# Last layer's scores by edge direction, a longer clock warm-up, and a new order of work in a fused four-layer kernel

**Profiler page.** How to read it: one execution, slowest core, us unless ns; L and a number is a source line. 1 busy time by engine, 2 the same in 40 slices (tenths; PEclk the granted TensorE clock), 3 DMA queues, 4 the chain that set the end, 5 groups by cost and what they waited for, 6 DMA issues and landing times.

```text
span 161.9 us, 4389 instructions; the slowest of 8 cores (160.2 to 161.9 us)
## 1 busy us (share of the span) xinstructions
PE 152.9 (94%) x1454; PEld 131.8 (81%) x1454; DVE 127.5 (79%) x478; ACT 117.7 (73%) x439; POOL 65.4 (40%) x126
## 2 busy tenths in 40 slices
PE   6999999999999999999999999899799999999983
PEld 5689999897989988898897767678678879898761
DVE  0558848688999999888788888867799678888872
ACT  3603979998887797768259999965999977833562
POOL 1213233648627445553352242152142043447940
PEclk9999999999999999999999999999999999999997
DMA  3999999500000000000000000000000000000002
GB/s 71 207 248 305 242 293 203 194 2 4 0 0 6 0 4 4 0 0 4 0 0 6 0 0 2 4 0 0 4 0 0 4 2 0 2 4 0 0 4 65
DMA packets 6461, 7.63 MB, mean 47 GB/s; under 512 B 547, under 2 KB 5464, under 8 KB 6440
## 3 DMA queue, kind: packets, MB, share of 16 engines
q1 hardware_dynamic: 6096, 7.14, 16.6%
q10 hardware_dynamic: 344, 0.22, 0.5%
HBM read 7.09 MB, written 0.26 MB: 45 GB/s over the span
## 4 chain that ended last, share of the span: by engine, by line
PE 79%; ACT 7%; DVE 6%; issue 3%; DMA 2%; POOL 1%; SPq 0%; DVEq 0%; POOLq 0%
PE bank L942 10%; PE bank L956 7%; ACT space L856 6%; PE bank L994 6%; PE bank L1009 5%; PE bank L1003 5%; PE bank L926 5%; PE bank L986 5%; PE bank L1020 5%; PE bank L961 4%; PE bank L920 3%; PE bank L1085 3%; PE bank L1147 3%; PE bank L1140 3%; PE bank L1077 2%
## 5 line engine op out<-in xcount | busy, mean ns | idle before, releaser
L641 POOL TENSOR_TENSOR rstd<-veps,half 128x1 f32<-128x1 f32 x24 | 13.2, 551 | 37.8 <-DVE veps L1252 29.7
L689 POOL TENSOR_TENSOR space<-space,frinv 128x256 f32<-128x256 f32 x32 | 19.3, 612 | 21.0 <-DVE frinv L1292 20.8
L802 ACT ACTIVATE space<-bank,fnegmax 128x128 f32<-128x128 f32 x64 | 22.8, 378 | 2.1 <-DVE fnegmax L1287 2.0
L856 ACT ACTIVATE space<-bank,negmax 128x128 f32<-128x128 f32 x64 | 23.0, 419 | 0.6 <-DVE negmax L1395 0.6
L827 ACT ACTIVATE mhid<-bank,col 128x128 f32<-128x128 f32 x48 | 13.8, 367 | 7.7 <-PE bank L956 7.6
L942 PE MATMUL bank<-mhT,w_qkv 128*128 128x128 f32 x128 | 17.0, 284 | 0.3 <-issue 0.2
L942 PEld LDWEIGHTS bank<-mhT,w_qkv 128*128 128x128 f32 x128 | 15.9, 200 | 0.9 <-DVE mhT L1265 0.5
L856 ACT ACTIVATION_READ_ACCUMULATOR space<-bank,negmax 128x1 f32 x64 | 16.5, 260 | 0.0
L956 PE MATMUL bank<-mhT,w_up 128*128 128x128 f32 x96 | 14.0, 281 | 0.3 <-DVE mhT L1265 0.3
L802 ACT ACTIVATION_READ_ACCUMULATOR space<-bank,fnegmax 128x1 f32 x64 | 13.9, 217 | 0.0
L1287 DVE TENSOR_REDUCE fnegmax<-bank 128x2 f32<-128x256 f32 x32 | 11.9, 414 | 1.9 <-PE bank L994 1.7
(11 more groups left out here) (184 smaller groups left out, 404.4 us busy)
## 6 DMA issues: line engine op xcount, KB each, us to landing
w_mod<-in_w_mod SPq DMA_DIRECT2D x1, 896.0 KB, 17.1
w_qkv<-in_w_qkv SPq DMA_DIRECT2D x1, 768.0 KB, 8.6
w_up<-in_w_up SPq DMA_DIRECT2D x1, 768.0 KB, 9.1
w_down<-in_w_down SPq DMA_DIRECT2D x1, 768.0 KB, 10.9
w_out<-in_L_cond_W_out SPq DMA_DIRECT2D x1, 512.0 KB, 14.4
w_l<-in_w_l SPq DMA_DIRECT2D x2, 256.0 KB, 8.7
w_raw<-in_w SPq DMA_DIRECT2D x1, 512.0 KB, 7.0
adj<-in_mask_BxSxSx_ik SPq DMA_DIRECT2D x1, 440.0 KB
```

The source lines that it names most:

```text
L641: pool.tensor_tensor(w[g].rstd[:, stat, 0:n], w[g].veps[:, stat, 0:n], half[:, 0:n], ALU.pow).then_inc(rstd_ready.of(g), 1)
L689: pool.tensor_tensor(p, p, wide(w[g].frinv[:, u, :], D), ALU.mult).then_inc(fnormed.of(g), 1)
L802: ins = act.activation(w[g].fprobs[:, u % NP, b, :], P.bank(("S", u))[:, tok(b)], ACT.Exp, bias=w[g].fnegmax[:, u, b:b + 1], accum_out=w[g ...
L856: ins = act.activation(w[g].probs[:, u % NP, i, :], P.bank(("A", u))[:, tok(i)], ACT.Exp, bias=w[g].negmax[:, u, i:i + 1], accum_out=w[g]. ...
```

**Timings so far.**

- median of 3 runs: 163.67 us (163.65 to 164.26)
- the profiled execution's own time: 163.63 us
- its span, slowest core (core 4): 161.9 us
- spans of cores 0 to 7: 161.9, 160.4, 160.7, 160.2, 161.9, 160.2, 161.5, 160.7 us
- start of the first L942 matmuls, cores 0 to 7: 8.14, 7.45, 7.83, 7.42, 8.47, 7.42, 8.13, 8.03 us
- length of the first eight L942 records, cores 0 to 7: 2.07, 1.16, 1.16, 1.16, 1.88, 1.16, 1.91, 1.16 us
- busy, core 4: PE, DVE, ACT, POOL: 152.9, 127.5, 117.7, 65.4 us
- busy POOL from 150 to 155 us, core 4: 4.56 of 5.00 us

**Task.**

```python
self_feat = vcq @ W_self.T + b_self
output = self_feat
for d in range(2):
    A = adj_f if d == 0 else jnp.swapaxes(adj_f, 1, 2)
    A = A[:, :, :20, :]
    cond, vb = A.sum(-1), A @ w_bias + b_bias
    qh = (self_feat @ Wq[d].T + bq[d]).reshape(B, N, 16, 8)
    kh = (self_feat[:, :20] @ Wk[d].T + bk[d]).reshape(B, 20, 16, 8)
    aff = jnp.einsum('bnhd,bmhd->bnhm', qh, kh) / np.sqrt(8)
    aff = jnp.where(cond[:, :, None, :] > 0, aff, NEG) + vb[:, :, None, :]
    w = jax.nn.softmax(aff, axis=-1)
    out_t = jnp.einsum('bnhm,bmf->bnhf', w, self_feat[:, :20])
    output = output + jnp.einsum('bnhf,hgf->bnhg', out_t, Wout[d]) + bout[d]
return exp_v + relu(output)
```

**Modification.** The scores of the last layer are computed by direction: for each of the two, one matmul with the identity puts the labels of 16 heads into 320 columns of one bank, and one matmul with all 128 rows of weights adds the scores. GpSimd spreads the keys of a direction over 16 heads (128 x 320) instead of 4 (128 x 80). VectorE clips 320 columns with one instruction instead of two of 160, and reads the limits by broadcast, so ScalarE's copy of them by head is gone. At the start 16 fills run instead of 12 and 2, and the two condition transposes stand behind them together; 4 fills instead of 3 stand ahead of the first LayerNorm's result. The four order strings and the dealt banks are new throughout (not shown).

```diff
@@ end_steps
-        both = [("S3", 2 * k), ("S3", 2 * k + 1)] if k < 2 else ...
+        both = [("S3", k)] if k < 2 else ...
@@ buffers
-            t.kbd = own("kbd", [D, n, 2, HS, NK3])
+            t.kbd = space[:, 6:8, :].rearrange("p s k -> p (s k)")[:, 0:2 * S4 * KS].rearrange("p (d a m) -> p d a m", d=2, m=NK3)
@@ GpSimd, block_keys
                     for d in range(2):
-                        kk = w[g].k3[:, d, b * NK3:(b + 1) * NK3].unsqueeze(1).to_broadcast([D, HS, NK3])
-                        ins = pool.tensor_tensor(w[g].kbd[:, b, d, :, :], kk, wide(head4[:, :], NK3), ALU.mult)
-                    ins.then_inc(kbd_ready.of(g), 1)
+                        kk = w[g].k3[:, d, :].unsqueeze(1).to_broadcast([D, S4 * HS, NK3])
+                        pool.tensor_tensor(w[g].kbd[:, d, :, :], kk, wide(head16[:, :], NK3), ALU.mult).then_inc(kbd_ready.of(g), 1)
@@ ScalarE, edges
-                        act.activation(ceiling[...], by_head, ACT.Copy).then_inc(ceiling_ready, 1)
@@ TensorE, front
-                            fill(P.bank("q_0"), 3)
+                            fill(P.bank("q_0"), 4)
@@ TensorE, last, u3 with k < 2
-                            for u in (2 * k, 2 * k + 1):
-                                label = edge0[...].unsqueeze(2).to_broadcast([D, 2, HS, NK3])
-                                pe.matmul(P.bank(("S3", u))[:, 0:2 * KS]..., ident[:, :], label, start=True, stop=False)
-                            for d in range(2):
-                                for u in (2 * k, 2 * k + 1):
-                                    ins = pe.matmul(P.bank(("S3", u))[:, d * KS:(d + 1) * KS], w[g].q3[strip(u), d, tok(0)],
-                                                    w[g].kbd[strip(u), 0, d, :, :]..., start=False, stop=(d == 1))
+                            label = edge0[:, 1, k, P.base * NK3:(P.base + 1) * NK3].unsqueeze(1).to_broadcast([D, S4 * HS, NK3])
+                            pe.matmul(scores[:, 0:S4 * KS].rearrange("p (a m) -> p a m", m=NK3), ident[:, :], label, start=True, stop=False)
+                            pe.wait_ge(*kbd_ready.nth(g, k))
+                            pe.matmul(scores[:, 0:S4 * KS], w[g].q3[:, k, tok(0)], flat(w[g].kbd[:, k, :, :]),
+                                      start=False, stop=True).then_inc(P.full_sem(("S3", k)), 1)
@@ TensorE, start
             pe.wait_ge(pool_setup, 2)
-            fill(ps[7], 12)
-            pe.wait_ge(cond_in, 16)
+            fill(ps[7], 16)
+            pe.wait_ge(silu_ready, 1)
             pe.transpose(ps[0][:, B:2 * B], cond_raw[:, :], ident[0:B, 0:B])
-            fill(ps[7], 2)
-            pe.wait_ge(silu_ready, 1)
             pe.transpose(ps[0][:, 0:B], cond[:, :], ident[0:B, 0:B]).then_inc(cols_turned, 1)
@@ VectorE, last, u3 with k < 2
-                            for u in (2 * k, 2 * k + 1):
-                                dve.scalar_tensor_tensor(dst, P.bank(("S3", u))[:, 0:2 * KS], NEG, cap, ALU.max, ALU.min)...
+                            cap = ceiling[:, P.base, k, :].unsqueeze(1).to_broadcast([D, S4 * HS, NK3])
+                            dve.scalar_tensor_tensor(w[g].p3[:, k, :, :], P.bank(("S3", k))[:, 0:S4 * KS]..., NEG, cap, ALU.max, ALU.min)...
```

More of the change, by code:

```diff
@@ L140, in end_steps @@
     for k in range(5):
-        both = [("S3", 2 * k), ("S3", 2 * k + 1)] if k < 2 else [("T3", k - 2)] if k < 4 else ["a3"]
+        both = [("S3", k)] if k < 2 else [("T3", k - 2)] if k < 4 else ["a3"]
         steps.append(Step("u3", k, (["vb"] if k == 0 else []) + both, (["vb"] if k == 0 else []) + both))
@@ L169 @@
     "PE": (
[L170 to L173, removed]
+        "BBeAAAeDBDABCeBAAeADAABDDDDCAeBeCDADDDAADDDADCAsADABCCDDDsAABADDAeCADCBeDADDADBDDDCDAsABDCBCsDDAABDA"
@@ L174 @@
+        "DACCDAAABDAMAMBCsBAMBAJCMJBBMMBJMsCCJMJBMBJJCBJMBJJCCCBCBMBJBCBCCJMJMJCMBeMCCBBJJBJBCCMCJBMJCJCBJCCJ"
+        "MJKKCKMJKKCJMSKSMKSLLMSLMKSLLKKSMSMSKLLLSVKVVSSLSLVLKVKLKVKLLLVSKVKKVLSVLLKVSKLVSKKVLSLKKTSSSTLLVTLT"
+        "TSSLUVTUSTVSUTUbUTTbUTUVUTbTbUVUVUTVbVUTUVTTUTVTTVUTUUTfUfTTUfcUcfUUfUUcddcdbcddbffbcfcddbcdfcd"
     ),
     "DVE": (
-        "AAsBsABDBDCDACBsBADADDACDADACDDDDDAACAABDBDDBDCABDAAABDAAADDDDDDACCDACBDADABeAACDDDDDBACeseADDeAABAs"
-        "DCeABDBMAACACMeBCCAMMBAJMBMsJeJBJMBJeMCMBJJBCBJCBMCBBJCJCMCJBCJBCBJJBMCJBCJeCBBJBCMMCCMCJJBCJMCBMJJJ"
@@ L178 @@
-        "CKMMKKCMJJSCKLSMSKLKKLKSKSMMSLLKMMVSLLKSSVLLVLKLVSKKLVKSKVSLVKLSVLKKVLSLVKSVLKLVSSLVLLSKKKLKSTTSLTSV"
-        "TLTSUTUVUSTSTbTUTUbVTVTUbVVTUUUbUUTVbVVTUVUTTTUVTTUffTUUfTUTTUUbfUcUbcfUUcdfdcfdccddcddfbcddbcf"
+        "ABsABsABCADBADAsDBABADCDDDAADDCDADAADDBDADCDADACABDCDDAeABDAACDDCADDeADDBCADACABDDDeABCCDBDsACBDADAA"
+        "eeADeDBAAAMCMBsAMMBBMAJeJCMeJMBCJsBJMBMJCJCBCBBJBCBJMCBJBJMCBCJCCCMJMJBBMBCJeBMCJBJBCMCCJCJBJMJJBCKC"
+        "CMMKMKKCJJJSKCLSMKSLKMLSLKKSLSKMMMVLSSLVKLLVLKLVKSKVKLSVLKLVSSKSLVLKVKLSKVSKLKLVSVSKLKVLLSSLKTSTTSVT"
@@ L180 @@
+        "LTLSSUVTUSUTTVbTTUUVbUUTbTTUVbUVUVUTVVUbVTUTTTUTTUVUTTTUffUUTfbUUUbcfUcfUcdfdcdfccddcddbfcfcbdd"
     ),
     "ACT": (
[L182 to L185, removed]
+        "ACCAADADBABBADAAABDsBDCDDDADDABADDDADDDDAABCCBAABeDDeAACBAsDDADCCAeDDCDDCADAADeDsBCADDDDBAeBADAsABAe"
@@ L186 @@
+        "AAAAsAeCDDBDBCeMAMCsCBJCMMJBMBJBCJJJMMBBBeJBJBCCCBMJBCBMMCCJJJMMMMBJCCJBJCMJBJJBBBBBCCCBKCCMMMCCJJCC"
+        "MJJCJKKCJLMLKMKLJMSSSSKKMLKSMLLKSLSKSLSKLSMVLKVVVSKKLKLSKVSLLKVLVLVSKLKLSKLKVLVVKKVVSKKLTSLLLLVSVTUT"
+        "USVVTSSSUTTTUTTSUTTVUUTTUUTUUVVUTUTSVbUbTTUUVVTTbVTUfTfTTcUcbUcUbUfUUUdffbccbbdfddffdcccddbdfcd"
     ),
     "POOL": (
-        "sAABBDCAsDAAsDsDsDCAACBBADDADDDDAAAADBBDBDAACsDCDBDBADADAADADACDBACCDDDADeDeDCADDABDBDDDAeeCCACBDCAe"
-        "DACBDAAMCAAAMABAAMeBMMMeBBJBJJBMJJMJJeCCBJBMeBCBBJCJCBBJCMCBJCBCCBCMJBJCCBBJJCCMMJJCMBCBMBMJJBJCKCJC"
@@ L190 @@
-        "JMCMJCJMSSLLMMSLKMLSLKMKKLKMLKSSKKMKKVSLKLLVLVVSSSKLVSLSKVLKSSVLLKSKVKLKKSLVVVLKSLKKKLLSKSVLVLTTTTLT"
-        "TSTSSUTSUSTVTUTVUUUUUUVbUUbTUVbTUTbUUTTTUVVUUUVUUUUUTVTTdVTVVfffTTTccbfbcfbcddfbffccfbddcdccddd"
+        "AsAABAsCBDDBDDAADDAAsABACADDAsDADADDCCDDCAABDDDBABCsAADADDDABAeDeCBDDDAACDeDBDADBBBAeDDAACCADeACAAAC"
+        "DDADADDAeBCeMBBACeMMBBBMBMBMJCCBJsMJMCCCCMeJBJJBCMJJBCBJMJBBJJCJCMCJCBBBMMJCBBBBCMMJCJCJCCJJBBCKCCKK"
+        "CKMJKMJMKCJMJJKSSKLLSSKSLKLMMSLLMSMMLVVSVKLSLVLSKKKSSVLKKKVLVVKLLSLKLKKLSSKLVLSSKLVSLKVSVVSLVLLKTTTT"
@@ L192 @@
+        "SSTTSLSUUUVUUTbTbUTVUVUUVbVVTVVTTTVTUTVTbUbUUUUUTUTUUUUUffTUTTTfTbbfUfdTcccbcddbfccfddccdfdfcdd"
     ),
@@ L194 @@
 BANK_OF = (
[L195 to L198, removed]
+    "0234567102435102570415360741543715247352142713264157603415762034536401562371452630527630154201756017"
+    "6450321745031452140673456073450276143502137105461075461237045037641502376451032746510372465103246751"
+    "3204651327604237562340526341025741560236173052176405217634017623504762315047365271635021741764132765"
+    "47216032713546201354762013546720317420635174206351740263571406253"
 )
@@ L408, in build @@
         keep = sb("keep", [D, B, 2, NK3])
-        nbias = sb("nbias", [D, B, 2, NK3])
-        ceiling = sb("ceiling", [D, B, 2 * HS * NK3])
+        ceiling = sb("ceiling", [D, B, 2, NK3])
         VS = HS * (4 * DH2 + DH2)
@@ L435, in group_buffers @@
             t.probsT = space[:, NP:2 * NP, :].rearrange("p s (i k) -> p s i k", i=HS)
-            t.p3 = space[:, 0:NP, :].rearrange("p s k -> p (s k)")[:, 0:S4 * 2 * KS].rearrange("p (u d i m) -> p u d i m", u=S4, d=2, i=HS)
-            t.p3T = space[0:KS, NP:NP + 2, :].rearrange("k p t -> k (p t)").rearrange("k (u d t) -> k u d t", u=S4, d=2)
+            t.p3 = space[:, 0:NP, :].rearrange("p s k -> p (s k)")[:, 0:S4 * 2 * KS].rearrange("p (d a m) -> p d a m", d=2, m=NK3)
+            t.p3T = space[0:KS, NP:NP + 2, :].rearrange("k p t -> k (p t)").rearrange("k (d u t) -> k d u t", u=S4, d=2)
             t.fyT = flat(t.fz[:, :, :])
@@ L530, in build @@
         bias_ready = sem("bias_ready")
-        ceiling_ready = sem("ceiling_ready")
         x_stored = sem("x_stored")
@@ L750, in last @@
                         pool.wait_ge(*max3_ready.nth(g, k))
-                        pu = w[g].p3[:, 2 * k:2 * k + 2, :, :, :].rearrange("p u d i m -> p (u d i) m")
+                        pu = w[g].p3[:, k, :, :]
                         pool.tensor_tensor(pu, pu, wide(w[g].nmax3[:, k, :], NK3), ALU.add).then_inc(shifted3.of(g), 1)
@@ L754, in last @@
                         pool.wait_ge(*rinv3_ready.nth(g, k - 2))
-                        pu = w[g].p3[:, 2 * k - 4:2 * k - 2, :, :, :].rearrange("p u d i m -> p (u d i) m")
+                        pu = w[g].p3[:, k - 2, :, :]
                         pool.tensor_tensor(pu, pu, wide(w[g].rinv3[:, k - 2, :], NK3), ALU.mult).then_inc(normed3.of(g), 1)
@@ L791, in edges @@
                         act.activation(labels, loaded, ACT.Copy).then_inc(adjf_ready, 1)
[L792 to L795, removed]
                     yield
@@ L894, in last @@
                             act.wait_ge(*shifted3.nth(g, k))
```

(53 more changed lines are left out.)

**Outcome.** New time over old: 1.1036, so slower.

| | before | after |
|---|---|---|
| median of four runs | 163.75 us | 180.75 us (180.47 to 181.09) |
| ratio | | 1.1036, 95% interval 1.0998 to 1.1074 |
| profiled execution's own time | 163.63 us | 180.60 us |
| its span, slowest core | 161.9 us | 178.9 us |
| cores below 0.9 of full granted clock | 0 | 4 in this execution; 6, 6 and 8 in the other three |

What follows compares the result with a forecast made beforehand. TensorE, busy for 152.9 of 161.9 us, was taken as the bound. 163.67 - 0.5 (scores) + 0.1 (GpSimd keys) - 0.8 (start) - 0.1 (orders and banks) = 162.4 us, between 161.4 and 163.4 us.

Steps and rivals of the forecast that it cites:

- The new orders and fewer banks held: In the engines' step orders and the dealt banks: counted as a gain of 0.1 us.
- a crowded GpSimd: Rival: warm-up changes nothing on late cores, GpSimd's added 3.2 us delays last batches' scores some 0.8 us: 164.0 us; slower 0.08.
- The term of the start: At the start, cores 0, 4 and 6 rise early: up to 1.2 us gained, weighed as 0.8 us.
- The doubt that the prediction kept: At the start: early rise at about two chances in three, as core 0 had no gap yet was late, and tiny transposes remain.
- The term of the scores: In the last layer: TensorE's half steps cost 0.06 us less, eight times, about 0.5 us; GpSimd's longer keys lose 0.1 us.
- most of it lies ahead of its crowded stretch: Of GpSimd's 3.2 us more for keys, most comes before its crowded 150 to 155 us, so only 0.1 us counts.

**Why the prediction was wrong.**

It said 162.4 us, from 161.4 to 163.4, and gave 0.08 to a slower kernel. The measured time is 180.75 us.

**The main cause, which the prediction did not have.** The new order of the steps puts the two first LayerNorm transposes ahead, and then sixteen query and key records and eight value records in one burst behind the warm-up transposes. On pairs of cores TensorE's granted clock then falls to 0.81 at about 12 us and stays there until about 172 us, and such a core of the changed kernel takes 178 to 179 us instead of 160 to 162 us. With that opening alone put into the old kernel that had the new start, three of four executions took 182.7 to 183.0 us, where without it all five took 162.7 to 162.8 us, on another chip. With three short waits inside the burst the changed kernel fell in none of ten executions and took 164.18 us, and with six such waits behind the burst instead it still fell in three of five, at 182.0 to 182.7 us. In all, 16 of 23 executions with the unbroken burst fell, and none of 14 with waits inside it. The failing step was "The new orders and fewer banks held I count as 0.1 us": the orders were taken for a small gain in waiting, and what they do to the clock was not asked. The rows of before could not have given the size, since no core fell there.

**The full clock was taken for granted.** The prediction treated TensorE's pace, once risen, as fixed, and its worst case was a crowded GpSimd at 164.0 us. The Trainium skill, page "TensorE: Matmul & The Clock Gate", section "Seeing it yourself", tells of a peak-current limiter that takes a whole die to 13/16 of the clock within about 5 to 20 us of a third core starting dense matmuls, and holds it while the load lasts. By that rule every execution of every kernel here would run at 0.81. The level, the time of the fall (12 us) and the holding (to about 172 us) agree with this trace. But the cores fall in pairs here, not by die: each of the 16 executions that fell, over four kernels, had whole pairs (0 and 1, 2 and 3, 4 and 5, 6 and 7) and no odd core. And TensorE was at work for 94% of the span in the kernel before, yet of its 47 executions that were timed beside the experiments only one fell (183.38 us; cores 4 and 5 at a mean clock of 0.82, cores 6 and 7 at 0.88). The measurement decides.

**The term of the start held where the start was changed alone.** It said that a longer, gapless warm-up would let the cores that ran at half pace until 10 us rise early, worth up to 1.2 us and weighed as 0.8 us. The start alone brought 163.81 to 162.77 us, 1.04 us, and all eight cores needed 1.16 us for their first eight records, where three had needed 1.88 to 2.07 us. It did not hold in every kernel: with the same start, core 2 of the changed kernel took 3.15 us for sixteen such records that took 2.05 us on the others, and with the old orders put back one core of eight still needed 1.87 us for its first eight. The doubt that the prediction kept, two chances in three, was in place. The fill transposes started 0.21 us apart at first and 0.11 us apart later (core 1 of the changed kernel). The Trainium skill, page "TensorE: Matmul & The Clock Gate", section "What's actually happening", says that "the default state is throttled, and activity releases the throttle", and the fills agree. Together with the new order the start seems to do harm: with the old start the changed kernel fell in six of ten executions, on 8 of 40 pairs of cores, and with the new one in four of four, on 12 of 16 pairs. The chip may have differed, so this is less certain than the rest.

**The term of the scores did not come, and its sign was probably wrong.** It counted 0.5 us of gain on TensorE against 0.1 us of loss on GpSimd. TensorE's label matmuls do take 0.54 us for a direction, as predicted; the score matmuls, for which the prediction's sum has 0.54 us too, took 0.54 to 0.77 us. Put into the old kernel alone, the new scores gave a ratio of 1.0036 (0.9997 to 1.0074). Put into the kernel with the new start they took 1.25 us more (164.02 against 162.77 us), but part of that is a core that began late and one that waited 1.31 us early; on the six undisturbed cores the span grew by about 0.4 us. The step that failed is "most of it lies ahead of its crowded stretch". The keys' operation grew as foreseen, from 325 to 733 ns, but the chain of waits passes through it: in the changed kernel, on a core that kept its clock, 1.37 us of keys stand in a stretch from 145.8 to 152.9 us in which GpSimd alone sets the end, where before TensorE's matmuls did. With the old orders put back it is 1.41 us of keys in a stretch from 147.8 to 151.3 us, again with the shift and the scaling of other batches queued behind them on the same engine.

**Together.** Without the fall the parts nearly cancel: the executions of the changed kernel with the old start that kept their clock took 163.74 to 164.81 us, a ratio of 1.0029 (1.0001 to 1.0057). Even then the kernel would have been no faster.

**What stays open.** That the unbroken first burst of real matmuls makes the fall likely is shown; why it does is not, since no trace measures current or voltage. It isn't the mere share of busy time. The old kernel with the new start alone was busy without a break from 10.1 to 16 us on core 0 and did not fall. With the new opening added it fell in three of four executions, although it pauses for 0.77 us behind the burst in the one that was traced. Nor is it the gap between fills and burst, as one core fell that had waited 0.32 us there. How much shorter the burst must be, whether a burst at half pace is spared, and why one pair falls and its neighbour doesn't, was not tried.

**What to carry to other kernels.**

An order of work that closes TensorE's last pauses near the start can cost ten per cent where it was meant to win one. Before the waits of a profile are read, read the granted clock core by core, over several executions, since one execution may keep what the next one loses. Three waits of TensorE for its own matmuls, about 0.2 us each, are a cheap test of whether a loss comes from the order itself or from the clock. And when work moves to an engine that counts as idle on average, look for its share in the last stretch of the chain.

**What the runs showed of the hardware that was not expected.**

- The granted clock falls to 0.81 on pairs of neighbouring cores, on the four cores of the profiled execution between about 11.8 and 12.4 us of each core's own span. It stayed there for about 160 us and was back at 1.00 in the last 7 us of the span.
- The fall is a matter of chance in each execution: six of ten, three of four, three of five, four of four for the kernels with the burst; none of 39 for the five with none of it or with pauses in it, and one of 51 for the kernel before.
- At 0.81 of the clock TensorE's busy time grew by 14% (150.5 to 171.5 us), not by the 20% of 1/0.83, the mean clock of that core, so not all of its time follows the clock.
